# Attention and FFN block on Trainium2: the output projection's weights loaded next to the key stacking, the FFN weights' scales taken between the row maxima

## Chip, cores and metric

The kernel runs on the 8 cores of one Trainium2 chip. Each core works on its own 512 tokens, with no exchange between cores. The metric is device microseconds of the slowest core, median of several runs.

## What is computed

Two batches of 2048 tokens with 512 features attend to 128 context rows of their batch with 16 heads of 32 features, and a linear layer follows whose inputs and weights are rounded to a 6-bit grid in blocks of 32. Cut to what matters:

```
def reference(x, ctx, mask, W_Q, W_K, W_V, W_O, weight, bias):
    q, k, v = layernorm(x) @ W_Q, ctx @ W_K, ctx @ W_V        # split in 16 heads of 32
    s = einsum('bhqd,bhkd->bhqk', q, k) / sqrt(32)            # masked keys: -inf
    x = x + merge_heads(softmax(s) @ v) @ W_O
    h = layernorm(x)
    hq, hs = mx_quantize(h)                                   # per block of 32: scale = max|.|/7.5,
    wq, ws = mx_quantize(weight)                              # value to the nearest of 63 grid points
    return x + (hq * hs) @ (wq * ws).T + bias
```

Each core gets 512 tokens (4 tiles of 128) and all weights, which are 512x512 float32, 1 MB each.

## The kernel before

The program is written by hand for five engines. Every engine has an instruction list of its own that it works through in order; semaphores join them. TensorE (PE) multiplies, VectorE (DVE), ScalarE (ACT) and GpSimd (POOL) do the rest, and SyncE (SP) issues every DMA. So all transfers stand in one queue, in the order of SP's list.

**Loads.** SP issues the mask, x, the context, W_K (two halves), W_Q (two halves), the FFN weights `wf_raw`, W_V and the bias without waiting for anything. W_O has no buffer of its own: `wo_raw` is `wk_raw`, so it can be loaded only when the key projection is done.

**Keys and queries.** Products run in two float32r parts (high and low), so for each chunk `c` of 128 features (4 heads) the queries leave PSUM three times: ACT writes the high part (`queries_hi`, `q_hi`) and a copy of it (`q_hi2`), DVE the low part (`queries_lo`, `q_lo`). SP then moves them from one partition layout to another, SBUF to SBUF: `k_stack` (4 DMAs of 192 KB, after `k_hi2` and `k_lo`), and for each chunk `stack_queries(c)` (4 DMAs of 192 KB into `q_stack`, L297), which waits for `q_hi2` and `q_lo` of that chunk.

**Row maxima.** PE's `maxima(c, i)` (L935) gives scores of high parts in three rotating PSUM banks, and DVE's `row_maxima(c, i)` (L693) takes the maximum over the keys. PE may write bank `n` again only when DVE has read it: `maxima` number n waits for `mx_ready` >= n - 2. After the maxima of 8 heads, `max_rows(g)` transposes them, ACT negates them, and SP's `stack_max(g)` (L302) puts them as row 96 into `q_stack`.

**Scores.** `scores(h)` (L970) for head 0 waits for `k_stacked`, for `q_stacked[0]` and for `max_stacked[0]`; heads 8 and up wait for `max_stacked[1]`. From there PE's list is written out by hand: scores, `weigh`, `sum_up`, `spread_reciprocals` (L1015), the transposes of the dequantised FFN weights (`wf_rows`), then the output projection (L865) and the FFN (L1091).

**FFN weights.** DVE's `w_scales(i)` is three instructions on block i of `wf_raw`: the block maxima (L698), the scale (L704) and its reciprocal (L710). POOL divides by the scale (`w_over`, L401), ACT rounds (`round_to_grid`, L506), POOL multiplies back (`times_scales`, L412). After the last row maximum and `w_scales(2)`, `w_scales(3)`, DVE splits W_O (`wo_hi_part`, L724, waits for `wo_in`), then the bias, then takes `reciprocals(0)`, for which PE's first `spread_reciprocals` waits.

In the kernel before, SP issues `wo_raw` after `stack_queries(0..2)` and `stack_max(0)` and before `stack_queries(3)`. DVE does `w_scales(0)`, then `queries_lo(0)`, then `w_scales(1)`, and then begins the row maxima.

Of the kernel before, what the change touches and what calls it, by code (L numbers as in the profile page):

```python
# [30 lines left out]
def attention_ffn(nc, x, ctx, mask, w_q, w_k, w_v, w_o, w_f, bias, out):  # L31
# [8 lines left out]
    KC = D // P  # L40
# [16 lines left out]
    def by_k(w):  # L57
        return w.rearrange("(k p) n -> p k n", p=P)
# [4 lines left out]
    with ExitStack() as es:  # L63
# [3 lines left out]
        def sem(name):  # L67
            return es.enter_context(nc.semaphore(name))
# [8 lines left out]
        wo_raw = wk_raw  # L77
# [92 lines left out]
        def half(n):  # L170
            return slice(n * HALF, (n + 1) * HALF)
# [6 lines left out]
        wo_in = sem("wo_in")  # L178
# [92 lines left out]
        @block.sync  # L271
        def _(sp):
            sp.dma_start(m_col[:], mask.rearrange("o k -> k o")).then_inc(mask_in[0], 16)
            for i in range(TILES):
                sp.dma_start(x1[:, i, :], x_tile[i]).then_inc(x_in[i], 16)  # L275
                if i == 0:
                    sp.dma_start(m_row[:], mask.to_broadcast([P, P])).then_inc(mask_in[1], 16)
            sp.dma_start(ctx_sb[:], ctx).then_inc(ctx_in, 16)
            for h in range(2):
                sp.dma_start(wk_raw[:, :, half(h)], by_k(w_k)[:, :, half(h)]).then_inc(wk_in[h], 16)  # L280
            for h in range(2):
                sp.dma_start(wq_raw[:, :, half(h)], by_k(w_q)[:, :, half(h)]).then_inc(wq_in[h], 16)  # L282
            sp.dma_start(wf_raw[:], by_k(w_f)).then_inc(wf_in, 16)
            sp.dma_start(wv_raw[:], by_k(w_v)).then_inc(wv_in, 16)
            sp.dma_start(bias_raw[:], bias.rearrange("(o n) -> o n", o=1)).then_inc(bias_in, 16)

            sp.wait_ge(k_hi2, 1)
            sp.wait_ge(k_lo, 1)
            for j in range(HPC):
                sp.dma_start(k_stack[0:3 * DH, j:HEADS:HPC, :].bitcast(F32),  # L290
                             k3[j * DH:(j + 1) * DH].bitcast(F32)).then_inc(k_stacked, 16)

            def stack_queries(c):
                sp.wait_ge(q_hi2, c + 1)
                sp.wait_ge(q_lo, c + 1)
                for j in range(HPC):
                    sp.dma_start(q_stack[0:3 * DH, c * HPC + j, :].bitcast(F32),  # L297
                                 q3[j * DH:(j + 1) * DH, :, c, :].bitcast(F32)).then_inc(q_stacked[c], 16)

            def stack_max(g):  # L300
                sp.wait_ge(negmax_ready, g + 1)
                sp.dma_start(q_stack[3 * DH:STACK, g * HPP:(g + 1) * HPP, :].bitcast(F32),  # L302
                             neg_max[:, g, :].bitcast(F32)).then_inc(max_stacked[g], 16)

            for c in range(KC - 1):
                stack_queries(c)
            stack_max(0)

            sp.dma_start(wo_raw[:], by_k(w_o)).then_inc(wo_in, 16)
            stack_queries(KC - 1)  # L310
            stack_max(1)
            sp.wait_ge(bias_lo, 1)
            sp.dma_start(bias_rows[1:2].bitcast(F32), bias_rest[:].bitcast(F32)).then_inc(bias_stacked, 16)
            for n, (i, columns, _) in enumerate(out_parts):
                sp.wait_ge(o_ready, n + 1)
                sp.dma_start(out_tile[i][:, columns], x1[:, i, columns]).then_inc(stored, 16)
            sp.wait_ge(stored, 16 * len(out_parts))
# [306 lines left out]
        def _(dve):  # L624
# [61 lines left out]
            def queries_lo(c):  # L686
                dve.wait_ge(q_hi, c + 1)
                lo(q3[:, 1, c, :], bank_q[c % 2][:], q3[:, 0, c, :], q_lo)

            def row_maxima(c, i):  # L690
                n = TILES * c + i
                dve.wait_ge(mx_full, n + 1)
                nc.vector.tensor_reduce(row_max[:, i, c * HPC:(c + 1) * HPC],  # L693
                                        bank_mx[n % 3][:].rearrange("p (h k) -> p h k", k=P), AX_X,
                                        ALU.max).then_inc(mx_ready, 1)

            def block_amax(m, src):
                nc.vector.tensor_reduce(amax[:, m, :], blocks(src), AX_X, ALU.max,  # L698
                                        apply_absolute_value=True).then_inc(amax_ready, 1)

            def block_scl(m):

                dve.wait_ge(amax_ready, m + 1)
                nc.vector.tensor_scalar(scl[:, m, :], amax[:, m, :], 1.0 / (FP6_MAX * FP8_DOWN), EPS_SCALE / FP8_DOWN,  # L704
                                        ALU.mult, ALU.max).then_inc(scl_ready, 1)

            def block_rscl(m):

                dve.wait_ge(scl_ready, m + 1)
                nc.vector.reciprocal(rscl[:, m, :], scl[:, m, :]).then_inc(rscl_ready, 1)  # L710

            def w_scales(i):
                dve.wait_ge(wf_in, 16)
                block_amax(i, wf_raw[:, i, :])
                block_scl(i)
                block_rscl(i)
# [6 lines left out]
                dve.wait_ge(wo_in, 16)  # L723
                nc.vector.tensor_copy(wo[0][:, c, :], wo_raw[:, c, :]).then_inc(wo_hi, 1)  # L724

            w_scales(0)
            queries_lo(0)
            w_scales(1)
            for c in range(1, KC):
                row_maxima(c - 1, 0)  # L730
                row_maxima(c - 1, 1)
                queries_lo(c)
                row_maxima(c - 1, 2)
                row_maxima(c - 1, 3)
            for i in range(TILES):
                row_maxima(3, i)
            w_scales(2)
# [459 lines left out]
```

## Time and profile before

| | us |
|---|---|
| median of 3 runs (lowest, highest) | 96.61 (96.44 to 97.38) |
| profiled execution: span of the slowest core, core 5 | 95.0 |
| spans of the other seven cores | 90.5 to 94.0 |
| median of the runs less that span | 1.6 |
| PE, DVE, ACT, POOL busy on core 5 | 79.7, 59.9, 41.3, 44.7 |
| DMA on core 5: bytes moved, mean rate | 11.68 MB, 123 GB/s |

The profiled execution has no time of its own beside its span: what lies around the span (start and end of the program) is read as the 1.6 us between it and the median. The span runs from a core's first instruction to its last. Times in rows are microseconds from the start of a core's span, and each core has its own start. "DMA share" is how busy the core's 16 DMA engines were; it can exceed 1 where packets overlap in time.

### The profile page before, as it was taken

The numbers are of one execution on the slowest core, as the hardware profiler recorded it, in microseconds if no ns is written. First come the engines' busy times: TensorE is split into PE (matmuls) and PEld (weight loads), VectorE is DVE, ScalarE is ACT, GpSimd is POOL, SyncE is SP. The second block draws the span as 40 slices with busy tenths as digits, with TensorE's granted clock in tenths as the row PEclk, the third lists the DMA queues.
The fourth block names the chain that finished last, engine by engine and source line by source line (L and its number), as shares of the span: only waits on it lengthen the run. The fifth ranks groups of instructions, "written<-read, shape, count | busy, mean of one in ns | idle before, by whom it ended". The sixth has DMA issues, their size and how long they took to land.

```text
span 95.0 us, 1447 instructions; the slowest of 8 cores (90.5 to 95.0 us)
## 1 busy us (share of the span) xinstructions
PE 79.7 (84%) x511; PEld 58.8 (62%) x511; DVE 59.9 (63%) x124; ACT 41.3 (43%) x70; POOL 44.7 (47%) x69
## 2 busy tenths in 40 slices
PE   0339489979958999699946999999999989999990
PEld 0239279968836876353420847578767778777880
DVE  0023791572799695929699657683597988843520
ACT  6000356695624227287977386700014453540200
POOL 6900552009999100401599997432015777854000
DMA  0218999999999989348940000000000000022041
GB/s 0 72 50 259 343 330 175 251 293 302 319 170 254 251 246 254 97 88 284 304 107 8 0 3 0 7 0 0 0 0 0 0 0 0 7 110 89 22 158 63
DMA packets 8889, 11.68 MB, mean 123 GB/s; under 512 B 929, under 2 KB 4769, under 8 KB 8882
## 3 DMA queue, kind: packets, MB, share of 16 engines
q1 hardware_dynamic: 8882, 11.59, 44.8%
q8 instruction: 4, 0.07, 0.3%
q14 instruction: 3, 0.02, 0.1%
HBM read 6.57 MB, written 1.05 MB: 80 GB/s over the span
## 4 chain that ended last, share of the span: by engine, by line
PE 46%; DMA 24%; SPq 13%; DVE 12%; ACT 1%; issue 1%
DMA wf_raw<-in_L_ffn_weight 15%; PE bank L865 13%; PE bank L1091 13%; DMA wk_raw<-in_L_xattn_W_O 9%; PE bank L1015 4%; PE bank L858 4%; DVE wo_hi L724 3%; PE bank L999 3%; SPq L280 3%; PE bank L916 3%; SPq L297 3%; SPq L282 3%; PE bank L985 2%; PE bank L1078 2%; SPq L275 2%; DVE scl L704 2%
## 5 line engine op out<-in xcount | busy, mean ns | idle before, releaser
L1091 PE MATMUL bank<-q,k_diag 128*128 128x512 f32 (+1 forms) x60 | 12.3, 356 | 0.2 <-ACT k_diag L482 0.2
L693 DVE TENSOR_REDUCE row_max<-bank 128x4 f32<-128x512 f32 x16 | 10.1, 679 | 2.2 <-PE bank L935 2.0
L345 POOL TENSOR_TENSOR rstd<-veps,mhalf 128x1 f32<-128x1 f32 x8 | 4.4, 552 | 14.0 <-DVE nmean L635 14.0
L1091 PEld LDWEIGHTS bank<-q,k_diag 128*128 128x128 f32 x60 | 9.4, 189 | 2.2 <-ACT k_diag L482 0.6
L599 ACT ACTIVATE wq_raw<-x,nmean 128x512 f32<-128x512 f32 x4 | 2.9, 724 | 13.0 <-DVE nmean L635 13.0
L970 PE MATMUL bank<-q_stack,k_stack 97*128 97x512 f32 x16 | 6.6, 471 | 2.2 <-issue 1.3
L412 POOL TENSOR_TENSOR wf_raw<-grid,scl 128x512 f32<-128x512 fp8e4 x4 | 4.4, 1091 | 8.4 <-ACT grid L506 8.4
L935 PE MATMUL bank<-k_diag,q 128*128 128x512 f32 x16 | 6.6, 445 | 1.5 <-DVE row_max L693 1.5
L545 ACT ACTIVATE wq_raw<-bank,mask_bias 128x512 f32<-128x512 f32 x8 | 5.3, 686 | 4.6 <-PE bank L970 4.5
L490 ACT ACTIVATE xn<-x,shift,rstd 128x512 f32<-128x512 f32 x4 | 3.2, 809 | 9.2 <-POOL shift L351 9.2
L482 ACT ACTIVATE q<-bank 128x512 fp32r<-128x512 f32 x8 | 4.7, 592 | 5.7 <-PE bank L916 4.6
L372 POOL TENSOR_TENSOR k_diag<-k,head_rows 128x512 fp32r<-128x512 f32 x4 | 4.2, 1060 | 6.3 <-ACT k L482 6.3
L872 PE MATMUL bank<-ident 128*128 128x128 f32 x20 | 4.7, 407 | 2.7 <-POOL upper L331 2.7
L626 DVE TENSOR_TENSOR q<-bank,q 128x512 fp32r<-128x512 f32 x8 | 5.3, 665 | 2.6 <-ACT q L482 2.6
L865 PE MATMUL bank<-wo_hi,xnT_hi 128*128 128x512 f32 x16 | 6.8, 427 | 0.0
L916 PE MATMUL bank<-xnT_hi,wq_hi 128*128 128x512 f32 x16 | 6.3, 396 | 0.5 <-DVE xnT_lo L626 0.5
L401 POOL TENSOR_TENSOR ratio<-wf_raw,rscl 128x512 f32<-128x512 f32 x4 | 4.4, 1102 | 5.0 <-DVE rscl L710 5.0
L418 POOL TENSOR_TENSOR wo_lo<-wk_raw,wo_hi 128x512 fp32r<-128x512 f32 x4 | 6.3, 1603 | 0.0
L865 PE MATMUL bank<-wo_hi,xnT_lo 128*128 128x512 f32 x16 | 6.3, 395 | 0.0
L865 PE MATMUL bank<-wo_lo,xnT_hi 128*128 128x512 f32 x16 | 6.3, 395 | 0.0
L916 PE MATMUL bank<-xnT_lo,wq_hi 128*128 128x512 f32 x16 | 6.3, 394 | 0.0
L916 PE MATMUL bank<-xnT_hi,wq_lo 128*128 128x512 f32 x16 | 6.3, 393 | 0.0
(104 smaller groups left out, 186.0 us busy)
## 6 DMA issues: line engine op xcount, KB each, us to landing
q_stack<-q SPq DMA_DIRECT2D x16, 192.0 KB, 4.4
x<-in_x SPq DMA_DIRECT2D x4, 256.0 KB, 8.2
wk_raw<-in_L_xattn_W_K SPq DMA_DIRECT2D x2, 512.0 KB, 10.0
wq_raw<-in_L_xattn_W_Q SPq DMA_DIRECT2D x2, 512.0 KB, 11.4
wf_raw<-in_L_ffn_weight SPq DMA_DIRECT2D x1, 1024.0 KB, 13.9
wv_raw<-in_L_xattn_W_V SPq DMA_DIRECT2D x1, 1024.0 KB, 15.5
wk_raw<-in_L_xattn_W_O SPq DMA_DIRECT2D x1, 1024.0 KB, 9.0
k_stack<-k SPq DMA_DIRECT2D x4, 192.0 KB, 6.1
```

What stands on the lines that cost most here:

```text
L345: nc.gpsimd.tensor_tensor(rstd[at], veps[at], mhalf[:], ALU.pow).then_inc(rstd_ready, 1)
L418: nc.gpsimd.tensor_tensor(wo[1][:, c, :], wo_raw[:, c, :], wo[0][:, c, :].bitcast(F32), ALU.subtract).then_inc(wo_lo, 1)
L482: nc.scalar.activation(dst, src, ACT.Copy, scale=scale).then_inc(ready, 1)
L545: nc.scalar.activation(probs(h), bank_st[h % 2][:], ACT.Exp, bias=mask_bias[:], scale=SCALE).then_inc(probs_ready, 1)
L626: nc.vector.tensor_tensor(dst, src, hi_part.bitcast(F32), ALU.subtract).then_inc(ready, 1)
L693: nc.vector.tensor_reduce(row_max[:, i, c * HPC:(c + 1) * HPC], bank_mx[n % 3][:].rearrange("p (h k) -> p h k", k=P), AX_X, ALU.max).then_ ...
L865: done = nc.tensor.matmul(dst, lhs(a, k), rhs(c, k), start=first and n == 0, stop=last and n == len(terms) - 1)
L872: nc.tensor.matmul(spare[:, 0:P], ident[:], ident[:], start=True, stop=True)
L916: last = nc.tensor.matmul(bank_q[c % 2][:], wq[a][:, k, col(c)], xnT[b][:, k, :], start=k == 0 and n == 0, stop=k == KC - 1 and n == 2)
L935: nc.tensor.matmul(bank_mx[n % 3][:], q3[:, 0, c, col(i)], k_diag[:, c, :, :].rearrange("p h k -> p (h k)"), start=True, stop=True).then_i ...
L970: nc.tensor.matmul(bank_st[h % 2][:], k_stack[0:STACK, h, :], q_stack[0:STACK, h, :], start=True, stop=True).then_inc(st_full, 1)
L1091: done = nc.tensor.matmul(ff[:, columns], xdT[part][i % 2][:, k, :], wf[c][:, k, columns], start=False, stop=part == 1 and k == KC - 1)
```

## The change

Two edits, with no instruction added or removed. In SP's list the load of W_O moves ahead of all query stacking: it is issued right behind the four `k_stack` DMAs. In DVE's list `w_scales(0)` and `w_scales(1)` move from around `queries_lo(0)` to behind the row maxima of chunk 0 and of chunk 1.

```
@@ SP @@
                 sp.dma_start(k_stack[0:3 * DH, j:HEADS:HPC, :].bitcast(F32),
                              k3[j * DH:(j + 1) * DH].bitcast(F32)).then_inc(k_stacked, 16)
 
+            sp.dma_start(wo_raw[:], by_k(w_o)).then_inc(wo_in, 16)
+
             def stack_queries(c):
...
             for c in range(KC - 1):
                 stack_queries(c)
             stack_max(0)
-
-            sp.dma_start(wo_raw[:], by_k(w_o)).then_inc(wo_in, 16)
             stack_queries(KC - 1)
             stack_max(1)
@@ DVE @@
-            w_scales(0)
             queries_lo(0)
-            w_scales(1)
             for c in range(1, KC):
                 row_maxima(c - 1, 0)
                 row_maxima(c - 1, 1)
                 queries_lo(c)
                 row_maxima(c - 1, 2)
                 row_maxima(c - 1, 3)
+                if c < KC - 1:
+                    w_scales(c - 1)
             for i in range(TILES):
                 row_maxima(3, i)
             w_scales(2)
```

## Rows read from the trace of the kernel before

**Rows 1.** Spans and mean granted TensorE clock of the cores

```profile
core 0: 93.5 us, clock 1.000
...
core 2: 94.0 us, clock 0.982
core 3: 91.8 us, clock 0.963
...
core 5: 95.0 us, clock 1.000
core 6: 90.5 us, clock 1.000
```

**Rows 2.** Timeline, PE: first scores on cores 0, 2, 3, 5, 6: start, duration [idle before <-releaser]

```profile
39.75 0.70 PE L970 MATMUL bank<-q_stack,k_stack 97*128 97x512 f32 x2 [0.52 <-DMA q_stack<-neg_max]
40.10 0.70 PE L970 MATMUL bank<-q_stack,k_stack 97*128 97x512 f32 x2 [0.38 <-DMA q_stack<-neg_max]
37.92 0.70 PE L970 MATMUL bank<-q_stack,k_stack 97*128 97x512 f32 x2 [0.56 <-DMA q_stack<-neg_max]
40.15 0.70 PE L970 MATMUL bank<-q_stack,k_stack 97*128 97x512 f32 x2 [0.75 <-DMA q_stack<-neg_max]
36.77 0.70 PE L970 MATMUL bank<-q_stack,k_stack 97*128 97x512 f32 x2 [0.52 <-DMA q_stack<-neg_max]
```

**Rows 3.** Timeline of SP's queue, core 5: start, duration of the issues, line, target and source

```profile
22.12 3.14 SPq L290 DMA_DIRECT2D k_stack<-k  x4
26.85 9.98 SPq L297 DMA_DIRECT2D q_stack<-q  x12
36.88 0.72 SPq L302 DMA_DIRECT2D q_stack<-neg_max  x1
37.65 0.88 SPq L309 DMA_DIRECT2D wk_raw<-in_L_xattn_W_O  x1
38.64 4.21 SPq L297 DMA_DIRECT2D q_stack<-q  x4
44.96 0.69 SPq L302 DMA_DIRECT2D q_stack<-neg_max  x1
```

**Rows 4.** Timeline of core 5, DVE and PE, behind the loads and behind the second maxima

```profile
24.32 0.69 DVE L698 TENSOR_REDUCE amax<-wf_raw 128x16 f32<-128x512 f32 x1 [2.28 <-DMA wf_raw<-in_L_ffn_weight]
...
25.98 0.25 DVE L710 RECIPROCAL rscl<-scl 128x16 f32<-128x16 f32 x1
...
28.88 0.51 PE L935 MATMUL bank<-k_diag,q 128*128 128x512 f32 x1 [1.45 <-DVE row_max L693]
...
46.69 2.51 DVE L724 CAST wo_hi<-wk_raw 128x512 fp32r<-128x512 f32 x2 [0.65 <-DMA wk_raw<-in_L_xattn_W_O]
...
49.62 0.70 PE L970 MATMUL bank<-q_stack,k_stack 97*128 97x512 f32 x2 [1.33 <-issue]
```

**Rows 5.** Stretches, core 5: busy times, then granted clock, DMA share, GB/s

```profile
22.00:23.00 1.00, 1.00 (x6) 0.83 (x5) 0.03 (x1) 0.81 (x2) 0.97 (x2) 1.00 1.05 348
24.00:32.00 8.00, 6.55 (x29) 5.02 (x29) 7.40 (x14) 3.17 (x6) 7.17 (x14) 1.00 1.14 248
32.00:36.00 4.00, 4.00 (x21) 3.11 (x20) 3.13 (x5) 1.38 (x3) 0.00 (x0) 1.00 0.91 243
36.00:39.00 3.00, 3.00 (x12) 1.77 (x10) 2.27 (x4) 2.19 (x4) 0.35 (x1) 1.00 0.96 241
39.00:41.00 2.00, 1.25 (x5) 0.68 (x4) 1.50 (x3) 0.35 (x1) 0.70 (x1) 1.00 0.10 17
```

**Rows 6.** DMA: W_O (KB each, us to landing), and all that write q_stack

```profile
wk_raw<-in_L_xattn_W_O SPq DMA_DIRECT2D x1, 1024.0 KB, 9.0
...
DMA to landing us min/median/max: 3.7/4.4/8.8
```

**Rows 7.** Core 4: a PE wait (timeline), and the stretch behind it (columns as in rows 5)

```profile
27.05 0.50 PE L935 MATMUL bank<-k_diag,q 128*128 128x512 f32 x1 [2.20 <-DVE row_max L693]
...
28.00:31.00 3.00, 3.00 (x9) 2.33 (x8) 2.02 (x4) 0.00 (x0) 1.33 (x2) 0.50 1.08 275
```

More of the change, by code:

```diff
@@ L291, in _ @@
                              k3[j * DH:(j + 1) * DH].bitcast(F32)).then_inc(k_stacked, 16)
+            sp.dma_start(wo_raw[:], by_k(w_o)).then_inc(wo_in, 16)
             def stack_queries(c):
@@ L307, in _ @@
             stack_max(0)
-            sp.dma_start(wo_raw[:], by_k(w_o)).then_inc(wo_in, 16)
             stack_queries(KC - 1)
@@ L724, in wo_hi_part @@
                 nc.vector.tensor_copy(wo[0][:, c, :], wo_raw[:, c, :]).then_inc(wo_hi, 1)
-            w_scales(0)
             queries_lo(0)
-            w_scales(1)
             for c in range(1, KC):
@@ L734, in _ @@
                 row_maxima(c - 1, 3)
+                if c < KC - 1:
+                    w_scales(c - 1)
             for i in range(TILES):
```

## The prediction

> **What bounds the kernel now.** I read the spans of the cores first. They differ, 90.5 to 95.0 us [rows 1], and the slowest decides, so I looked for the moment from which all cores take the same time. It is the first scores matmul. On core 0 it starts at 39.75 and the span ends 93.5 - 39.75 = 53.75 us later; on core 2, 94.0 - 40.10 = 53.9; on core 3, 91.8 - 37.92 = 53.9; on core 6, 90.5 - 36.77 = 53.7 [rows 1, 2]. Cores 1, 4 and 7 follow the same pattern. Core 5 alone takes 95.0 - 40.15 = 54.85. So a core's span is the start of its first scores, T0, plus 53.8 us, and on core 5 plus 1.05 more.
>
> Next: what releases T0? On every core it is the transfer of the negated maxima into the query stack [rows 2]. On core 5 SP issues it at 36.88 and PE starts at 40.15, 3.27 us later [rows 2, 3]. It stands in the queue behind the twelve query transfers, issued from 26.85 on, with almost no pause [rows 3].
>
> Then the extra 1.05 us of core 5. The chain of waits passes through W_O: issued at 37.65, landed 9.0 us later, at 46.65 [rows 3, 6]. DVE waits 0.65 us for it and begins the split at 46.69 [rows 4]. The second transfer of maxima, issued at 44.96, lets PE go on only at 49.62, after 1.33 us idle: 4.66 us against the 3.27 of the first [rows 3, 4]. Its only difference is that W_O and four query transfers stand ahead of it.
>
> Last, the DMA engines, which do the work ahead of T0. They are full: share 1.14 from 24 to 32 us, 0.91 from 32 to 36, 0.96 from 36 to 39; only behind the last query transfers they fall to 0.10 [rows 5].
>
> **The change part by part: W_O.** The issue moves from 37.65 to where the key stacking ends, 22.12 + 3.14 = 25.26 [rows 3].
>
> Gain: W_O is in SBUF long before 46.69, so DVE's 0.65 us is gone, and nothing large stands ahead of the second maxima, so PE's 1.33 us goes too. Both belong to core 5's extra 1.05 us. When they are gone, what is late next is what all other cores show: T0 + 53.8. So core 5 gains 1.05 and the others nothing. From core 5's present T0 the span would be 40.15 + 53.8 = 93.95.
>
> Cost: W_O now lies ahead of all twelve query transfers and of the first maxima, in the one queue. It brings 1024 KB, 1.05 MB. Loads of weights alone ran at 348 GB/s (22 to 23 us), which makes 3.0 us; the mixed stream of 24 to 32 us ran at 248 GB/s, which makes 4.2 us [rows 5, 6]. I take 3.0, since W_O has the form of those loads. Not all of it reaches T0, as the engines had room. Against a share of 1.0 the room from 32 to 39 us is 4 x 0.09 + 3 x 0.04 = 0.5 us; against the 1.14 that they reach when more is queued it is (4 x 0.23 + 3 x 0.18) / 1.14 = 1.3 us [rows 5]. I take 0.8, nearer to the first, as a part of that room came while SP waited for the next queries and stays where it is if these come no earlier. T0 moves by 3.0 - 0.8 = 2.2 us. The ends are 3.0 - 1.3 = 1.7 and 4.2 - 0.5 = 3.7.
>
> SP issues W_O in 0.88 us [rows 3]. Query transfers of chunk 0 wait for that, but then they only enter a queue that is already long, so it costs nothing; without the queue it would cost up to 0.9 us on chunk 0 and nothing on chunk 2, which waits for its data.
>
> [...]
>
> **The scales.** DVE's first `w_scales` waits 2.28 us for the FFN weights and is done at 25.98 + 0.25 = 26.23, so one costs 26.23 - 24.32 = 1.9 us there [rows 4]. Ahead of the row maxima stand two of them, and PE pays for that with 1.45 us idle before it may write the first bank again [rows 4]. Both go. What the edit gives to chunk 1 it takes back later: with three banks PE runs at most three maxima ahead of DVE, and DVE now stops for 1.9 us behind chunk 0 and again behind chunk 1, while the maxima of the next chunk and its `queries_lo` stand behind that on DVE. Following both lists on core 5, with ACT's high part of chunk 1 unchanged, I get the low part of chunk 2 between 1.0 us earlier and 0.4 us later. The issue of the first maxima would move with it. The change of T0 from this is nothing as long as the DMA queue is over 1 us behind its issues, which the 2.2 us of W_O make it. If that cover were gone, it would be worth -1.0 to +0.4 us. POOL and ACT only get the first two scales a few microseconds later: POOL's division and ACT's rounding of block 0 stand behind the queries of chunk 3 anyway. `w_scales(2)` and `w_scales(3)`, on the path behind T0, stay where they are.
>
> **The sum.** T0 = 40.15 + 2.2 = 42.35, span 42.35 + 53.8 = 96.15, time 96.15 + 1.6 = 97.75, rounded 97.8. The other cores move by the same 2.2, from an earlier T0: core 2 to 40.10 + 2.2 + 53.9 = 96.2, the same.
>
> **The rivals.**
>
> *The transfer slots in free of charge.* Engines drain W_O in the room between stacking transfers, and the issue of the first maxima, not the queue, sets T0. Then core 5 is at 93.95 and core 2 at 94.0, time 95.6: faster by 1.0%. With the scales' gain on top it would be 94.6. For it: the share from 32 to 39 us is under that of 24 to 32. Against: query transfers landed at best 3.7 us and at median 4.4 us behind their issue, and the twelve are issued at the pace at which they land [rows 3, 6]. Chance 0.12; a part hidden, 96.1 to 97.2, has 0.13 more.
>
> *The wait lowers TensorE's clock.* This is the case well on the slow side. The wait ahead of T0 grows from 0.75 us to some 3. On core 4 a wait of 2.20 us was followed by three microseconds at granted clock 0.50, 1.2 GHz in place of 2.4 [rows 2, 7]. In 3 us at half clock PE does 1.5 us of work less; ACT's exponentials cover a part, I take 1.2 us. Time 97.8 + 1.2 = 99.0. It decides when the wait gets as long as that of core 4. Against: waits of 0.75 and 1.45 us on core 5 left its clock at 1.000. The Trainium skill, "TensorE: Matmul & The Clock Gate", part 1, says that the gate follows how busy PE has recently been; core 4's row agrees. Chance 0.15.
>
> *W_O stalls the queue.* Issued at 37.65, it left the engines nearly empty from 39 to 41 us, 17 GB/s [rows 3, 5]. If these 2 us are the load's own and not hidden behind the key stacking, everything behind it stalls: T0 = 44.35, time 99.8. Against: at 25.3 us there are still some microseconds of other work in the queue. Chance 0.08.
>
> *It does not do what it says.* W_V and the key stacking may hold the queue so long that the order hardly matters, or SP's issue stalls; T0 as before and 96.6. Chance 0.05.
>
> **How the numbers follow.** The forecast, 97.2 to 98.5, has 0.47, of which a fifth lies within 1% of 96.61 (95.64 to 97.58; about what a measurement of this kernel can tell from no change). Faster by over 1%: most of the first rival's upper half, 0.09. Within 1%: 0.03 of that rival, 0.13 partly hidden, 0.05 no effect, 0.09 of the forecast: 0.30. Slower by over 1%: 0.38 + 0.15 + 0.08 = 0.61. The forecast's own range is 97.2 to 98.5. For 8 in 10 I leave out the free case below 96.0 and the last part of the stalls: 96.1 to 99.5.
>
> **What would show it.** W_O issued near 25.3 and landed before 38; the first scores, still released by the maxima transfer, near 42.3 on core 5, with PE idle over 2 us before them; span less T0 at 53.8 on all cores, core 5 included; no wait for W_O on DVE and none for the second maxima on PE; PE's 1.45 us wait on the first row maxima gone and a wait near the last maxima of chunk 1 in its place; the DMA share above 1 until about 40 us. The prediction is wrong if the first scores start before 40.5 us, or if the time from there to the end is not constant.

## The result and the profile after

The changed kernel takes 102.55 us (median of 4 runs, 102.36 to 102.74) against 96.64 us for the kernel before in the same session. The ratio is 1.060, 95% interval 1.054 to 1.066. The forecast was 97.8 us with a range of 96.1 to 99.5: the direction is right, the size is not. The loss is 5.9 us, the forecast said 1.2. Some executions of every kernel here fall into a slower state of the chip; medians are over all executions, ratios leave these out.

Spans and granted clocks of the cores after; the slowest is core 0 now [rows 1]:

```profile
core 0: 101.0 us, clock 0.965
...
core 2: 96.8 us, clock 0.947
core 3: 98.3 us, clock 0.931
...
core 5: 96.5 us, clock 0.982
core 6: 95.5 us, clock 0.964
```

Timeline of PE after, first scores on cores 0, 2, 3, 5, 6, as in [rows 2]:

```profile
45.54 1.19 PE L970 MATMUL bank<-q_stack,k_stack 97*128 97x512 f32 x2 [8.03 <-DMA q_stack<-neg_max]
41.35 1.19 PE L970 MATMUL bank<-q_stack,k_stack 97*128 97x512 f32 x2 [6.79 <-DMA q_stack<-neg_max]
42.90 1.19 PE L970 MATMUL bank<-q_stack,k_stack 97*128 97x512 f32 x2 [5.15 <-DMA q_stack<-neg_max]
41.19 1.19 PE L970 MATMUL bank<-q_stack,k_stack 97*128 97x512 f32 x2 [4.55 <-DMA q_stack<-neg_max]
40.60 0.70 PE L970 MATMUL bank<-q_stack,k_stack 97*128 97x512 f32 x2 [4.17 <-DMA q_stack<-neg_max]
```

Two things are to be seen. First, PE on these cores now idles 4.2 to 8.0 us for the maxima, where it idled 0.4 to 0.8 [rows 2], and the first scores start at 45.54 us on the slowest core instead of 40.15. Second, the two matmuls take 1.19 us instead of 0.70 on four of these five cores. The time from there to the end is again nearly constant, but at another value: 101.0 - 45.54 = 55.46 on core 0, 55.45 on core 2, 55.40 on core 3, 55.31 on core 5; on core 6, where the first scores are quick, 54.9. It was 53.8. So of core 0's 6.0 us over core 5 before (101.0 against 95.0), 45.54 - 40.15 = 5.4 lie ahead of the first scores, and behind them 55.46 - 54.85 = 0.6: some 1.65 more that nearly every core has, less the 1.05 that only core 5 had.

SP's queue on core 0 after, as in [rows 3]: start, duration of the issues, line, target and source.

```profile
21.87 3.64 SPq L290 DMA_DIRECT2D k_stack<-k  x4
25.56 0.64 SPq L293 DMA_DIRECT2D wk_raw<-in_L_xattn_W_O  x1
26.29 10.61 SPq L299 DMA_DIRECT2D q_stack<-q  x12
36.95 0.82 SPq L304 DMA_DIRECT2D q_stack<-neg_max  x1
37.88 2.91 SPq L299 DMA_DIRECT2D q_stack<-q  x4
```

The first maxima are issued at 36.95, as before (36.88 on core 5). What is late is their landing. The chain of waits (start, duration) gives the transfer 8.46 us; before, the whole way from issue to first scores took 3.27:

```profile
36.95 8.46 DMA q_stack<-neg_max
...
45.54 1.19 PE bank L970 x2
```

SP itself is held up as well. On the same core ACT has the negated maxima ready long before SP issues them:

```profile
33.97 0.59 ACT L482 ACTIVATE neg_max<-bank 8x512 fp32r<-8x512 f32 x1 [2.59 <-PE bank L945]
```

They are ready at 34.56 and issued 2.4 us later. As means of the eight cores the gap is 2.0 us after and 0.5 before. On core 0 after, SP has no stop for data among its twelve query issues, and they still take 10.61 us; on core 5 before they took 9.98, of which 2.8 us were such stops. So on these cores SP needs some 0.9 us for an issue with W_O in the queue, and 0.6 without.

Stretches of core 0 after, columns as in [rows 5]:

```profile
32.00:36.00 4.00, 4.00 (x20) 2.84 (x18) 3.61 (x8) 1.65 (x3) 1.05 (x1) 1.00 1.07 263
36.00:39.00 3.00, 1.51 (x5) 0.56 (x3) 2.62 (x5) 0.69 (x2) 1.05 (x1) 1.00 1.08 264
39.00:45.00 6.00, 0.00 (x0) 0.00 (x0) 0.00 (x0) 0.00 (x0) 0.00 (x0) 0.81 1.03 256
46.00:49.00 3.00, 3.00 (x6) 1.68 (x6) 0.00 (x0) 1.36 (x3) 0.00 (x0) 0.50 0.05 17
```

From 39 to 45 us no compute engine does anything, and the DMA engines are full at 256 GB/s. Then, from 46 to 49 us, TensorE's granted clock is 0.50 (1.2 GHz) while PE is 100% busy with 6 matmuls.

The row maxima and W_O after, on PE and DVE of core 0, against [rows 4]:

```profile
30.66 0.50 PE L935 MATMUL bank<-k_diag,q 128*128 128x512 f32 x1 [0.35 <-DVE row_max L693]
...
53.08 0.69 DVE L724 CAST wo_hi<-wk_raw 128x512 fp32r<-128x512 f32 x2
```

The 1.45 us wait of PE has become 0.35 us, at the last maxima of chunk 1. DVE no longer waits for W_O.

### The profile page after: what moved, and what is told of

The parts are those of the page before. It is cut to its first block, busy times and chain, and to the rows that moved or that the text cites. A ratio compares the mean times of both kernels' runs of the same rounds, so it can differ in the third digit from the quotient of the medians.

```text
span 101.0 us, 1447 instructions; the slowest of 8 cores (95.5 to 101.0 us)
## 1 busy us (share of the span) xinstructions
PE 81.5 (81%) x511; PEld 60.0 (59%) x511; DVE 56.2 (56%) x124; ACT 41.3 (41%) x70; POOL 44.2 (44%) x69
## 3 DMA queue, kind: packets, MB, share of 16 engines
HBM read 6.57 MB, written 1.05 MB: 75 GB/s over the span
## 4 chain that ended last, share of the span: by engine, by line
PE 50%; DMA 18%; SPq 17%; ACT 6%; POOL 3%; issue 2%; DVE 1%; ACTq 0%; POOLq 0%
PE bank L1091 12%; PE bank L865 12%; SPq L299 10%; DMA ctx_sb<-in_ctx 9%; DMA q_stack<-neg_max 8%; PE bank L858 5%; PE bank L901 4%; SPq L290 3%; PE bank L1015 3%; PE bank L970 3%; PE bank L999 3%; PE bank L954 3%; PE bank L892 2%; PE bank L985 2%; POOL wf_raw L412 2%
## 5 line engine op out<-in xcount | busy, mean ns | idle before, releaser
L970 PE MATMUL bank<-q_stack,k_stack 97*128 97x512 f32 x16 | 8.2, 568 | 9.0 <-DMA q_stack<-neg_max 8.0
L970 PEld LDWEIGHTS bank<-q_stack,k_stack 97*128 97x128 f32 x16 | 3.0, 213 | 11.9 <-issue 8.7
L412 POOL TENSOR_TENSOR wf_raw<-grid,scl 128x512 f32<-128x512 fp8e4 x4 | 5.1, 1280 | 2.7 <-ACT grid L506 2.7
```

What stands on the lines that cost most here:

```text
L412: nc.gpsimd.tensor_tensor(blocks(dequantised(m)), blocks(grid[:, m % 2, :]), per_block(scl[:, m, :] if m < TILES else dscl[:, m - TILES, : ...
L970: nc.tensor.matmul(bank_st[h % 2][:], k_stack[0:STACK, h, :], q_stack[0:STACK, h, :], start=True, stop=True).then_inc(st_full, 1)
```

## The experiments

For each run I read three numbers on all eight cores: T0, the start of the first scores; T0 less the start of the key stacking (the first `k_stack` issue), which takes out how early a core's loads came and is given as the mean of the eight cores; and the rest, span less T0, as a mean too. A number with a plus sign is what T0 less key stacking has over the 17.5 us of the kernel before. The kernel before has 17.5 us from key stacking to T0 and a rest of 53.9 as means of the cores, and 40.15 as its latest T0; the changed kernel has 22.1, 55.4 and 45.54. The ratios are to the kernel before on the same chip; that kernel's median was 96.8 to 98.9 us on these chips, with more spread than in the first session, so the intervals are wide and the traces carry more than the times. Each trace is one execution. Four variants with the same 1 MB ahead of the query stacking and no spare matmuls (the change, W_O only, spare load from HBM, chunk 3 held) differ by 0.5 us in T0 less key stacking, and single cores of one run by up to 4 us.

| kernel | median us | ratio (95%) | T0 less key stacking | latest T0 | rest |
|---|---|---|---|---|---|
| scales only | 96.89 | 0.997 (0.988 to 1.006) | 17.5 | 40.75 | 54.4 |
| a quarter of W_O early | 97.49 | 1.005 (0.996 to 1.014) | 18.5 | 42.45 | 54.1 |
| half of W_O early | 99.77 | 1.035 (1.016 to 1.054) | 19.2 | 42.35 | 54.8 |
| W_O only | 101.87 | 1.059 (1.046 to 1.073) | 21.6 | 44.70 | 54.6 |
| spare load from HBM | 103.27 | 1.067 (1.049 to 1.084) | 21.7 | 46.57 | 55.3 |
| spare copy in SBUF | 103.38 | 1.073 (1.059 to 1.088) | 21.0 | 46.59 | 55.3 |
| W_O and a spare load, 2 MB | 106.06 | 1.097 (1.085 to 1.108) | 25.1 | 47.89 | 55.4 |
| W_O ahead of chunk 2 | 103.18 | 1.049 (1.027 to 1.071) | 22.7 | 45.77 | 55.4 |
| W_O ahead of the maxima | 103.65 | 1.056 (1.046 to 1.067) | 23.5 | 46.74 | 55.4 |
| changed + PE kept busy | 101.80 | 1.053 (1.037 to 1.070) | 22.8 | 46.27 | 53.9 |
| changed + chunk 3 held | 101.86 | 1.038 (1.021 to 1.054) | 21.9 | 44.72 | 55.5 |
| changed + both | 100.62 | 1.027 (1.017 to 1.036) | 21.9 | 44.92 | 53.8 |
| changed + maxima on ACT | 100.18 | 1.040 (1.019 to 1.060) | 20.1 | 42.94 | 55.3 |
| scales + maxima on ACT | 96.64 | 0.998 (0.991 to 1.006) | 16.9 | 39.99 | 54.1 |

**One edit at a time.** The change's two edits apart:

```
-            sp.dma_start(wo_raw[:], by_k(w_o))      # behind stack_max(0)
+            sp.dma_start(wo_raw[:], by_k(w_o))      # ahead of stack_queries(0); scales as before
```

> W_O's load moved as in the change, scales left where they were. Theory A (the whole loss is W_O ahead of the query stacking in the one queue, T0, the start of the first scores, moves by 4 to 6 us, and the rest of the span grows from 53.8 to 55.4 us since TensorE's clock falls in the longer wait): 102 to 103 us, ratio to before 1.05 to 1.065, T0 on the slowest core 44 to 46, rest 55.4. Theory B (the moved scales delay DVE and with it the maxima, and W_O only adds my 2.2 us): 99 us or less, ratio under 1.03.

Measured 101.87 us, ratio 1.059, the same as the whole change (1.060). T0 less key stacking is 21.6 us, the latest T0 44.70, and the rest 55.4 to 55.5 on the four cores with the latest T0: theory A.

> The scales moved as in the change, W_O's load left in its old place. Theory A: PE's 1.45 us wait on the first maxima goes, the queries of chunk 2 are ready up to 1 us earlier, T0 moves by 0 to -1 us, rest 53.8: 95.6 to 96.7 us, ratio 0.99 to 1.00. Theory B: T0 later by 1 to 3 us, 98 to 99.5 us.

Measured 96.89 us, 0.997. From the start of the key stacking the maxima are issued 0.6 us earlier on average (13.8 us against 14.4), but the first scores follow 3.7 us behind the issue instead of 3.1. So T0 less key stacking stays at 17.5 us, and the slowest core gains nothing. The rest is 53.7 to 53.9 on five cores; three had 55.0 to 56.4, which raises the mean in the table. The scales neither cause the loss nor save anything. W_O's place is the whole of it as far as these runs can tell; theory B falls.

**TensorE's clock.** In PE's list of the changed kernel:

```
             maxima(3, 1)
+            keep_warm(24, bank_st[0])
             scores([0, 1])
```

> The changed kernel with 24 spare 128x128 matmuls of the identity on PE just ahead of the first scores, in the wait; nothing else differs. Theory A (1.65 us of the loss is TensorE's clock at half speed behind the wait): the granted clock stays 1.00 behind T0, the rest of the span returns to 53.8 to 54.3, the time falls to 101 to 101.5 us. Rival (PE is not what bounds that stretch, the longer rest has another cause): no change, 102.5 us.

Cores of this run:

```profile
core 1: 99.3 us, clock 1.000
...
core 3: 101.6 us, clock 0.980
...
core 6: 98.2 us, clock 1.000
```

PE on core 1 of this run (timeline, first scores), and the same core's stretch from 46 to 49 us with the columns of rows 5:

```profile
45.62 0.70 PE L970 MATMUL bank<-q_stack,k_stack 97*128 97x512 f32 x2 [1.50 <-DMA q_stack<-neg_max]
```

```profile
46.00:49.00 3.00, 2.97 (x10) 1.41 (x8) 1.31 (x3) 2.17 (x4) 0.00 (x0) 1.00 0.04 16
```

Core 1 starts its scores at 45.62, as late as core 0 of the changed kernel, but they take 0.70 us again, the clock stays at 1.00, and 10 matmuls fit into the three microseconds where 6 did. The rest is 53.6 to 53.8 us on seven cores. On core 3 PE waited 2.35 us more behind the spare matmuls, the clock fell and the rest was 55.3; on core 6 it waited 2.49 us and the clock stayed, so the length of that wait alone does not decide it. The 1.65 us behind T0 are the clock: the spare matmuls change nothing else behind T0. The total, 101.80 us, is not clearly better, with the latest T0 at 46.27; on three other cores the spare matmuls end behind the maxima and set T0 themselves.

**How much the bytes cost.** Half early, the other half in the old place; and a quarter early likewise:

```
+            sp.dma_start(wo_raw[:, 0:2], by_k(w_o)[:, 0:2]).then_inc(wo_in, 16)
...
             stack_max(0)
+            sp.dma_start(wo_raw[:, 2:4], by_k(w_o)[:, 2:4]).then_inc(wo_in, 16)
```

> The changed kernel with only half of W_O (512 KB) loaded early, the other half in the old place. Theory A1 (the delay goes by the bytes in the queue): half of the changed kernel's delay of T0, some 2.5 to 3 us, and the clock falls less or not: 98.5 to 100 us. Theory A2 (a load from HBM in the stacking stream costs a fixed stall of some 2 us beside 2.6 us of bytes per MB): T0 later by 3.3 to 4 us, clock falls: 100.5 to 101.5 us. Theory C (free until it fills the room): 97 us.

Measured 99.77 us; T0 less key stacking 17.5 + 1.7. The shift lies below both A1's and A2's, and the time is in A1's range. The rest, 54.8 us as a mean, shows that the clock fell on part of the cores.

> The changed kernel with only a quarter of W_O (256 KB) loaded early. Theory 1: T0 less the start of the key stacking 18.5 us (+1.0). Theory 2: 19.3 us (+1.8). Room that the first bytes fill: 17.5 us (0), in which case the half's 1.7 us and the whole's 4.5 us lie on one line of 5.7 us a MB behind 0.2 MB of room.

Measured 97.49 us, ratio 1.005, +1.0 us, with a rest of 54.1: the clock mostly holds. The mean is theory 1's shift, but it is not shared evenly: cores 1 and 5 have 20.3 and 20.5 us from key stacking to T0, the other six 16.9 to 18.8, among the 16.0 to 19.5 of the kernel before, and on four of these the first scores follow the issue of the maxima after 2.9 to 3.1 us, as before. So on most cores a quarter costs nothing that can be told from the spread, on two some 3 us, and the time is the same within its interval.

With a spare second load, `sp.dma_start(xn[:], by_k(w_o))` right behind W_O, for which ACT waits before it writes that buffer:

> The changed kernel with a spare 1 MB load from HBM (into the normalised x, which is free then) right behind W_O, so 2 MB ahead of the query stacking. T0 less the start of the key stacking was 17.5 us before and 22.1 us in the changed kernel, as means over the cores. Theory 1 (price by the mixed stream's rate): 26.3 us or more, time 106.5 to 108. Theory 2 (a fixed stall once, then 3.0 us a MB): 25.1 us, time 105 to 106.

Measured 106.06 us, +7.6. The second MB costs 25.1 - 22.1 = 3.0 us, as theory 2 had it, and not the 4.2 of the mixed stream. Put together: a quarter +1.0, a half +1.7, the whole +4.6 (4.1 to 4.6 in the four variants named above), two +7.6. A line of 3.0 us for each 1024 KB from zero gives 0.8, 1.5, 3.0 and 6.0. The small doses lie near it; whole and double lie 1.6 us above. So between half and whole some 1.4 us are added once. Neither theory has both facts.

**Whose bytes.** W_O stays in its old place, and a spare transfer into the same buffer stands at the early place; SP waits for it before it issues W_O:

```
+            sp.dma_start(wo_raw[:], by_k(w_o)).then_inc(spare_in, 16)     # or x1[:] as the source
...
+            sp.wait_ge(spare_in, 16)
             sp.dma_start(wo_raw[:], by_k(w_o)).then_inc(wo_in, 16)
```

> The kernel with only the scales moved (W_O in its old place), plus a spare load of W_O from HBM at the early place, which is loaded again later. Theory A1 (any 1 MB ahead of the query stacking costs its full transfer, and the room that I counted is not there; HBM stalls add to it): T0 as in the changed kernel, on average 3.5 to 4 us later than before, over 100 us. Rival (it is something about what W_O's early landing does to the rest): T0 as before, 97 us.

Measured 103.27 us, +4.2: what W_O is for plays no part, 1 MB in that place does it.

> The same with the spare 1 MB copied from x in SBUF (8 KB rows) in place of HBM. Theory bytes: T0 later by the time of 1 MB at some 400 GB/s, 2.6 us, nearly as with HBM. Theory HBM stall: T0 later by 2.6 us at most and at least 1 us less than with the HBM load, and the spread between cores stays as in the kernel before, since no core waits for the memory that it shares with others.

Measured 103.38 us, +3.5, with latest T0 46.59. The time is as long as with the HBM load, so HBM is not the cause of the loss. The mean shift is 0.7 us smaller, little more than the 0.5 by which variants with the same bytes differ; the spread between cores stays wide (T0 39.5 to 46.6), against what the stall theory said. The copy has 8 KB rows where the load has 2 KB ones, so it isn't the same in every respect. On five cores of this run the first scores follow the issue of the maxima after 2.8 to 3.1 us, as in the kernel before; there only the issue is late, since SP was held up. As a mean of the cores it comes 16.4 us behind the start of the key stacking, against 14.4 before.

**Which place.** `sp.dma_start(wo_raw...)` ahead of `stack_queries(2)`, and ahead of `stack_max(0)`, where it swaps with one neighbour:

> Scales moved, and W_O issued between the query transfers of chunk 1 and of chunk 2. Theory (whatever stands ahead of the first maxima in the queue delays T0, at any place): T0 3.5 to 5 us later than before, 101 to 103 us. Rival (SP has a pause there, since the queries of chunk 2 are not ready, and W_O fills it): T0 1 to 2.5 us later, 98 to 99.5 us.

> Scales moved, and W_O issued just ahead of the first maxima instead of just behind them: one position in SP's list. Theory (strict order in the queue): the maxima land no sooner than W_O, 6.6 to 9 us behind the issue in place of 3.1, so T0 is 4 to 6 us later than before, 101.5 to 103.5 us. Rival (small transfers overtake): T0 as before, 97 us.

Measured 103.18 us (+5.2) and 103.65 us (+6.0). The pause of SP ahead of chunk 2 hides nothing, and one position in the list is worth 6 us of T0. The closer W_O stands to the maxima, the more it costs in these runs; that its start is then no longer hidden behind the key stacking is my reading, not shown. SP's queue on core 3 of the second kernel:

```profile
35.78 0.73 SPq L309 DMA_DIRECT2D wk_raw<-in_L_xattn_W_O  x1
36.56 1.14 SPq L303 DMA_DIRECT2D q_stack<-neg_max  x1
```

PE's scores start there at 46.74, 10.2 us behind the issue of the maxima and just behind W_O's landing (35.78 + 10.6 = 46.38). Six more cores show the same, 0.3 to 0.4 us behind W_O's landing. Core 0 does not:

```profile
35.10 0.61 SPq L309 DMA_DIRECT2D wk_raw<-in_L_xattn_W_O  x1
35.76 0.73 SPq L303 DMA_DIRECT2D q_stack<-neg_max  x1
...
42.38 1.19 PE L971 MATMUL bank<-q_stack,k_stack 97*128 97x512 f32 x2 [5.41 <-DMA q_stack<-neg_max]
```

W_O took 9.0 us there and landed at 44.1, and the scores that need the maxima had started at 42.38. So the order in the queue holds mostly, but not strictly: the small transfer was complete 1.7 us or more before the large one issued ahead of it.

**Who shares the engines.** `sp.wait_ge(max_stacked[0], 16)` ahead of `stack_queries(3)` in the changed kernel, alone and with the spare matmuls:

> The changed kernel, but SP waits for the first maxima to land before it issues the four query transfers of chunk 3. In the changed kernel these were issued at 37.9 on core 0, over 7 us ahead of the maxima's landing, so DMA engines that are done early go on to them while the slowest still work for T0. Theory (they take part of the shared rate, up to 384 packets at 130 a microsecond): T0 1 to 2 us earlier on average and on the slowest core, 100.5 to 101.5 us. Rival (engines don't disturb each other, the queue ahead decides alone): T0 as in the changed kernel, 102.5 us.

> The same with the 24 spare matmuls in the wait. If both terms are real they add up: T0 as with the hold alone, rest 53.8, 99 to 100 us; what is left over the kernel before, 2.5 to 3.5 us, is W_O's own bytes. If the matmuls themselves end after the maxima, T0 comes no earlier than some 5.5 us behind the last row maxima, and the gain of the hold is not seen on the early cores.

The hold moves T0 by nothing that can be told from the spread: 21.9 against 22.1 us. Its time, 101.86 us, lies between the two expectations; the changed kernel was not timed on that chip, so the time decides nothing. Here is what the queue moved on core 0 from the start of the key stacking to the landing of the maxima, in the kernel before (21.91 to 39.55), after (21.87 to 45.34), and with the hold (21.95 to 44.52):

```profile
DMA packets 3629, 4.50 MB, mean 255 GB/s; under 512 B 288, under 2 KB 1824, under 8 KB 3627
```

```profile
DMA packets 4482, 6.12 MB, mean 261 GB/s; under 512 B 354, under 2 KB 1890, under 8 KB 4480
```

```profile
DMA packets 4110, 5.45 MB, mean 242 GB/s; under 512 B 307, under 2 KB 1843, under 8 KB 4108
```

After, 1.62 MB more pass in that time, of which W_O is 1.05; the rest are mainly queries of chunk 3. With the hold 0.67 MB are gone, the mean rate falls from 261 to 242 GB/s, and the maxima are hardly sooner. So those bytes had cost T0 nothing, and the mean rate says little here. That some of the 16 engines are done early and one that is late decides would fit, but these traces do not tell the engines apart. With both edits the time is 100.62 us, and the rest 53.7 to 53.9 us on every core: the clock term gone, the bytes' term left. On five cores T0 is set by the spare matmuls.

**A queue of their own for the maxima.** ACT issues `stack_max` right behind `negate_max`, instead of SP, in the changed kernel and in the one with only the scales moved:

> The changed kernel with the maxima transfers on ACT's queue. Theory (T0 is late since the maxima stand behind W_O and twelve query transfers in one queue): T0 now waits for the queries of chunk 0 alone, landed near 39 on the slowest core, and moves from 45.5 to 39.5 to 41; the clock does not fall; heads 4 to 7 wait a little for their queries: 97.5 to 99.5 us. Rival (the DMA engines are shared in turn by both queues and the maxima's rows are slow too): T0 stays over 43, 101 us or more.

> The kernel with only the scales moved, and the two transfers of negated maxima issued by ACT right behind the negation, on ACT's own queue, instead of by SP. Theory (the single queue sets T0 and the second stop): maxima land within 3 us of their issue whatever SP has queued, T0 0.3 to 1 us earlier than with the scales alone, the wait ahead of head 8 gone: 95.3 to 96.3 us. Rival (the engines, not the queue, are the limit): landing no sooner, same time; ACT loses its issue time, up to 0.3 us.

In the changed kernel this gives 100.18 us: 2 us of T0 come back, not 5. On core 6 the chain reads:

```profile
34.88 0.59 ACT neg_max L475
35.50 6.81 DMA q_stack<-neg_max
42.30 0.14 issue
42.44 1.19 PE bank L970 x2
```

The maxima still take 6.81 us from their issue. As means of the cores the first scores follow the issue after 6.8 us, against 7.0 in the changed kernel; but ACT issues 13.3 us behind the start of the key stacking, right after the negation, where SP came to it after 15.1. So of the 2.0 us that come back, 1.8 are the earlier issue, and the other queue makes the landing itself no faster. Without W_O ahead of them it is 96.64 us, ratio 0.998 with an interval across 1: no version here beats the kernel before clearly.

## Why the prediction was right or wrong

*What bounds the kernel* held: T0 is the landing of the first maxima on all cores, and the span is T0 plus a constant, though that constant is no longer 53.8 but 55.3 to 55.5 on seven cores. Core 5's extra 1.05 us is gone. One reading of [rows 3] was wrong: the twelve query issues were not "with almost no pause". SP stopped three times for data, 2.8 us in total, and the last four were issued only from 34.04 on. Before, the first scores followed the issue of the maxima after 2.8 to 3.3 us on all eight cores, so a long queue ahead of them was not shown by these rows.

*W_O's gain* held: DVE doesn't wait for it, and PE reaches the second maxima without a stop.

*W_O's cost* is the step that failed: "I take 3.0 ... I take 0.8 ... T0 moves by 3.0 - 0.8 = 2.2 us", with 3.7 as the upper end. Measured as a mean of the cores it is 4.6 us (22.1 - 17.5), and 5.4 from slowest core to slowest core. The price of a MB, 3.0 us, agrees with the second MB, which costs 25.1 - 22.1 = 3.0. Taking 0.8 us off for room was wrong: for the whole of W_O nothing comes off, and even the quarter costs 1.0 us as a mean, though two cores bring most of that. A mean share of 0.91 over 16 engines need not be room on the one that ends last; this is argued, since the traces do not tell the engines apart. And 1.6 us come on top that the sum didn't have. SP's issue time, which the sum put at nothing, may be a part: SP reaches the maxima 15.1 us behind the start of the key stacking, against 13.8 with the scales alone moved. A hole in the traffic looks like a part as well. This is core 0 of the changed kernel from 28 to 31 us:

```profile
28.00:31.00 3.00, 2.65 (x12) 1.86 (x11) 2.93 (x7) 0.85 (x2) 1.96 (x8) 1.00 0.69 144
```

The share falls to 0.69, which loses 0.9 us of engine time. But the deepest hole is on core 3, here from 28 to 29 us:

```profile
28.00:29.00 1.00, 1.00 (x6) 0.84 (x5) 1.00 (x3) 0.00 (x0) 1.00 (x7) 1.00 0.01 2
```

And core 3 has the shortest way from key stacking to T0 of all eight, 20.75 us, against 23.7 on core 0. The copy from SBUF has late cores too, without such a hole. So the hole does not explain the 1.6 us; their cause stays open, as does why the cores spread more (T0 40.6 to 45.5 after, 36.8 to 40.2 before).

*The clock* was named as a rival of chance 0.15, "1.2 us", when the wait gets as long as core 4's 2.20 us. It happened on seven of eight cores and costs 1.65 us. It is the second step that failed: the sum put it at nothing, though the forecast's own wait, "some 3" us, was already longer than core 4's. By the forecast's own terms that is 97.8 + 1.2 = 99.0. The Trainium skill's page "TensorE: Matmul & The Clock Gate", part 1, on a gate that follows how busy PE has been, agrees with the pair of runs with and without the spare matmuls.

*The scales* held: PE's 1.45 us wait goes, a short one comes at the end of chunk 1, and T0, counted from the key stacking, does not move.

*The free rival* and *no effect* are refuted. *The stalled queue*, at 99.8, was closest in time, as one that adds to T0, but not by its mechanism alone.

With 3.0 for the bytes, nothing off for room, 1.6 for the unexplained part and 1.65 for the clock, the sum is 40.15 + 4.6 + 55.45 = 100.2, with 1.6 around it 101.8. The last 0.8 us are what T0 moves on the slowest core beyond the mean, 5.4 - 4.6. The 1.6 and the 0.8 are measured, not explained.

## What to carry to other kernels

A transfer that nobody needs soon is not free in front of one that the next stage waits for: here 1 MB cost its whole transfer time, 3.0 us, and half as much again, and the room that a mean DMA share seemed to show was not there to subtract. Compare cores before trusting a mean, since the slowest sets the time. Look also at when SP comes to its issue, not only at how long a transfer takes. Look for the small transfer that releases a stage and keep large ones behind it, as the kernel before did with W_O. When an edit makes TensorE wait longer than a wait that was followed by half clock in the trace before, add the half clock behind the wait to the sum, as a term and not as a rival.

## What the runs showed of the hardware

A queue of its own doesn't give a transfer priority. With the maxima issued from ACT's queue, the first scores follow the issue after 6.8 us as a mean of the cores when W_O stands early in SP's queue, and after 3.7 us when it does not (3.4 to 3.8 on the eight cores). The Trainium skill's page "DMA: Bandwidth & Descriptors", section "Issuing engines are not separate DMA queues", says that DMAs of different engines run on the same 16 DMA engines and interleave; this run agrees.

Within one queue a small transfer can be complete before a large one that was issued ahead of it: on core 0 of the run with W_O ahead of the maxima, by 1.7 us or more. On the other seven cores the scores started 0.3 to 0.4 us behind the large one's landing.

TensorE's granted clock falls only well into the wait and comes back only well behind it. Stretches of core 0 after, whose PE had been idle since 37.5 us and works from 45.54 on:

```profile
42.00:43.00 1.00, 0.00 (x0) 0.00 (x0) 0.00 (x0) 0.00 (x0) 0.00 (x0) 0.85 1.08 266
43.00:44.00 1.00, 0.00 (x0) 0.00 (x0) 0.00 (x0) 0.00 (x0) 0.00 (x0) 0.50 1.07 260
...
49.00:50.00 1.00, 1.00 (x5) 0.57 (x4) 0.67 (x2) 0.59 (x1) 0.00 (x0) 0.74 0.00 0
50.00:51.00 1.00, 1.00 (x6) 0.42 (x5) 1.00 (x3) 0.41 (x1) 0.00 (x0) 1.00 0.00 0
```

DVE split W_O's first two chunks in 2.51 us before [rows 4] and in 0.69 us after, from 53.08 on. POOL's timeline tells the two apart. Core 5 before, then POOL and DVE of core 0 after:

```profile
46.68 1.05 POOL L412 TENSOR_TENSOR wf_raw<-grid,scl 128x512 f32<-128x512 fp8e4 x1 [0.96 <-ACT grid L506]
47.68 1.23 POOL L401 TENSOR_TENSOR ratio<-wf_raw,rscl 128x512 f32<-128x512 f32 x1
```

```profile
51.79 1.05 POOL L401 TENSOR_TENSOR ratio<-wf_raw,rscl 128x512 f32<-128x512 f32 x1 [13.98 <-DVE rscl L710]
53.96 1.98 POOL L412 TENSOR_TENSOR wf_raw<-grid,scl 128x512 f32<-128x512 fp8e4 x1 [1.12 <-ACT grid L506]
54.29 0.74 DVE L724 CAST wo_hi<-wk_raw 128x512 fp32r<-128x512 f32 x2
```

Before, POOL's instruction began at 46.68, just ahead of the split, and the split took 2.51 us. After, POOL stood idle from 52.84 to 53.96, and the first pair took 0.69. The second pair overlapped with POOL and took no longer, 0.74 us; there it was POOL's instruction that took 1.98 us instead of 1.05. So where the two overlap, one of them is stretched, and it is not always DVE's. No run was made to take this apart from other causes.
